# Quarter-size output stores, reordered first projection tile and delayed spills in an SSM plus mixture-of-LoRA kernel

**Profile.** One profiled execution on the slowest core, in us unless ns is written; L12 is line 12 of the kernel. 1 busy time (PEld: TensorE's weight loads), 2 busy tenths in 40 slices (PEclk: granted clock), 3 DMA queues, 4 the chain that ended last, 5 costly groups with the idle time before them and its releaser, 6 DMA issues.

```text
span 1474.5 us, 13267 instructions; the slowest of 8 cores (1458.4 to 1474.5 us)
## 1 busy us (share of the span) xinstructions
PE 993.0 (67%) x3837; PEld 396.0 (27%) x3837; DVE 454.0 (31%) x954; ACT 193.9 (13%) x402; POOL 178.8 (12%) x221
## 2 busy tenths in 40 slices
PE   1555346676776778235487688768769719998885
PEld 0133132112221223012133233323324204443332
DVE  2022126337355459004322222132220003433332
ACT  1300012333433322000100100010010000000000
POOL 6700000441622414000000000000000000000000
PEclk9855558878888989667688788778879959999998
DMA  7300006848738229985000200020033274667776
GB/s 129 124 0 1 7 1 235 285 137 255 251 113 265 87 86 231 188 211 168 1 0 0 115 0 1 0 114 0 0 62 54 85 176 194 243 245 268 242 259 227
DMA packets 25520, 186.59 MB, mean 127 GB/s; under 512 B 7592, under 2 KB 8361, under 8 KB 12522
## 3 DMA queue, kind: packets, MB, share of 16 engines
q1 hardware_dynamic: 9274, 84.52, 16.2%
q0 software_dynamic: 12720, 34.11, 13.6%
q10 hardware_dynamic: 3456, 67.11, 12.2%
HBM read 119.15 MB, written 83.89 MB: 138 GB/s over the span
## 4 chain that ended last, share of the span: by engine, by line
PE 36%; DMA 28%; DVE 11%; issue 9%; POOL 6%; another core or an unknown queue 5%; ACT 4%; DVEq 1%; ACTq 0%; POOLq 0%; SPq 0%
PE psA L978 15%; DMA XF<-xsp_f 13%; DMA xsp_b<-U 6%; POOL sqs L272 3%; DMA Bt_hi<-bt_in 3%; PE psA L1066 3%; PE ps L823 2%; DMA U<-u_in 2%; DVE cvt L727 1%; DVE sqs L817 1%; PE psX L870 1%; PE psA L711 1%; DMA xsp_f<-U 1%; PE psS L688 1%
## 5 line engine op out<-in xcount | busy, mean ns | idle before, releaser
L978 PE MATMUL psA<-X,At_sb 128*128 128x512 bf16 x1024 | 252.9, 410 | 0.0
L1066 PE MATMUL psA<-htl_b,Bt_hi 128*128 128x512 bf16 x512 | 137.1, 391 | 41.8 <-DMA Bt_hi<-bt_in 41.8
L1073 DVE SCALAR_TENSOR_TENSOR XF<-psA,XF 128x512 f32<-128x512 f32 x128 | 88.0, 691 | 203.6 <-PE psA L1066 116.8
L1066 PE MATMUL psA<-htl_a,Bt_lo 128*128 128x512 bf16 x512 | 137.3, 392 | 17.2 <-DVE XF L1073 17.2
L978 PEld LDWEIGHTS psA<-X,At_sb 128*128 128x128 bf16 x1024 | 105.8, 105 | 139.1 <-issue 39.5
L272 POOL TENSOR_TENSOR sqs<-ubf 128x512 bf16<-128x512 bf16 x128 | 131.0, 1055 | 48.3 <-PE ps L277 30.3
L264 PE MATMUL ps<-ubf,sumw 128*128 128x512 bf16 x128 | 60.7, 474 | 71.3 <-ACT ubf L259 71.3
L732 DVE TENSOR_TENSOR U<-U,cvt 128x512 f32<-128x512 f32 x128 | 89.9, 702 | 13.7 <-DVE cvt L727 0.5
L259 ACT CAST ubf<-U 128x512 bf16<-128x512 f32 x128 | 73.0, 615 | 152.8 <-PE ps L264 45.1
L711 PE MATMUL psA<-ln1w,cm_T 128*128 128x512 bf16 x320 | 92.0, 386 | 0.0
L727 DVE TENSOR_TENSOR cvt<-psA,Rb 128x512 f32<-128x512 f32 x128 | 87.5, 684 | 5.3 <-PE psA L717 5.1
(11 more groups left out here) (228 smaller groups left out, 690.0 us busy)
## 6 DMA issues: line engine op xcount, KB each, us to landing
U<-u_in SPq DMA_DIRECT2D x16, 2048.0 KB, 9.2
xsp_f<-U ACTq DMA_DIRECT2D x16, 2048.0 KB, 12.1
XF<-xsp_f SPq DMA_DIRECT2D x32, 1024.0 KB, 5.6
y_out<-XF ACTq DMA_DIRECT2D x8, 4096.0 KB, 17.2
xsp_b<-U POOLq DMA_DIRECT2D x16, 1024.0 KB, 12.5
X<-xsp_b SPq DMA_DIRECT2D x3, 4096.0 KB, 12.4
At_sb<-at_in POOLq DMA_DIRECT2D x32, 256.0 KB, 49.3
X<-xsp_b SPq DMA_DIRECT2D x2, 2048.0 KB, 10.9
```

Source lines behind the costliest of these rows:

```text
L978: P.op("tensor", lambda e, kr=kr, db=db, pb=pb, xb=xb: e.matmul(psA.ap()[:, pb * 512:(pb + 1) * 512], At_sb.ap()[:, db * 1024 + kr * 128:d ...
L1066: P.op("tensor", lambda e, d=d, kbo=kbo, kb=kb, pb=pb, s1=s1, bt=bt: e.matmul(psA.ap()[:, pb * 512:(pb + 1) * 512], bt.ap()[:, kbo * DM + ...
L1073: P.op("vector", lambda e, dd=dd, pb=pb, xf=xf: e.scalar_tensor_tensor(xf.ap()[:, dd * 512:(dd + 1) * 512], psA.ap()[:, pb * 512:(pb + 1) ...
```

**Starting point.**

- time, median of 3: 1474.58 us (1474.52 to 1480.46)
- profiled execution: its time / span of its slowest core: 1476.14 / 1474.5 us
- spans of the 8 cores: 1458.4 to 1474.5 us
- TensorE matmul busy: 993.0 us (67%)
- VectorE / ScalarE / GpSimd busy: 454.0 / 193.9 / 178.8 us
- DMA: 186.59 MB, mean 127 GB/s

**Computes.**

```python
# x: (2, 8192, 4096) f32, rows are independent
def attn(u):                       # long convolution along the last axis, L = 4096
    K = s4_kernel(...)             # from a 64-state DPLR system
    y = irfft(rfft(u, n=2*L) * rfft(K, n=2*L), n=2*L)[..., :L]
    return y + D[0] * u

def ffn(x):                        # 64 rank-16 experts, top 16 by score
    scores = x @ Wr.T
    top_vals, top_idx = top_k(scores, 16)
    G = zeros(N, 64); G[n, top_idx] = softmax(top_vals)
    h = einsum('nd,krd->nkr', x, A)            # 4096 -> 1024
    out = einsum('nkr,kdr->nd', h * G[:, :, None], B)   # 1024 -> 4096
    return out * 2.0

x = x + attn(layernorm(x))
x = x + ffn(layernorm(x))
```

**Change tried.** Three edits. In the last supertile of stage 1 the spills of quarters 2 and 3 wait, on their queues, until the second half of `At_sb` has landed. In supertile 0 of stage 2 the first four groups `kr` run one after the other, each in its own PSUM bank; then come their four gate products, and then all 8 steps of the next supertile's statistics. In stage 3 the 4 MB store of a step becomes four stores of 1 MB, each started when its own four output blocks are done; the loads' wait for the stores counts accordingly.

```diff
             if c % 2 == 1:
                 q = c // 2
                 P.wait("scalar", "v_xe", vxe_b + 8 * (q + 1))
+                if s == 3 and q >= 2:
+                    P.wait("scalar", "at2", 16 * 16)
                 P.dma("scalar", lambda e, s=s, buf=buf, q=q: e.dma_start(
                     out=bass.AP(xsp_f, s * 128 * 16384 + q * 4096, [[16384, 128], [1, 4096]]),
                     in_=buf.ap()[:, q * 4096:(q + 1) * 4096]), "spf")
                 P.wait("gpsimd", "v_xe", vxe_b + 8 * (q + 1))
+                if s == 3 and q >= 2:
+                    P.wait("gpsimd", "at2", 16 * 16)
                 P.dma("gpsimd", lambda e, s=s, buf=buf, q=q: e.dma_start(
                     out=bass.AP(xsp_b, s * 128 * 16384 + q * 4096, [[16384, 128], [1, 4096]]),
                     in_=buf.ap()[:, q * 4096:(q + 1) * 4096]), "spb")
...
-        for kr in range(8):
+        kr_start = 0
+        if s == 0:
+            kr_start = 4
+            for kr in range(4):
+                if kr == 3:
+                    P.wait("tensor", "gq", gq_done[0])
+                for db in range(NBLK):
+                    P.op("tensor", lambda e, kr=kr, db=db, xb=xb: e.matmul(
+                        psA.ap()[:, kr * 512:(kr + 1) * 512],
+                        At_sb.ap()[:, db * 1024 + kr * 128:db * 1024 + (kr + 1) * 128],
+                        blk_ap(xb, db), start=(db == 0), stop=False))
+                P.op("tensor", lambda e, kr=kr: e.matmul(
+                    psA.ap()[:, kr * 512:(kr + 1) * 512],
+                    A1row.ap()[0:1, kr * 128:(kr + 1) * 128],
+                    nm2.ap()[0:1, 0:512],
+                    start=False, stop=True), inc="t_h")
+            for kr in range(4):
+                if kr >= 1:
+                    P.wait("tensor", "s_gp", kr)
+                P.op("tensor", lambda e, kr=kr: e.matmul(
+                    psS.ap()[:, :], rghx.ap()[64:128, kr * 128:(kr + 1) * 128],
+                    ghx.ap()[64:128, 0:512], start=True, stop=True), inc="t_gr")
+                P.wait("scalar", "t_gr")
+                if kr >= 2:
+                    P.wait("scalar", "v_ht", kr - 1)
+                P.op("scalar", lambda e, kr=kr: e.copy(
+                    grep.ap()[:, (kr % 2) * 512:(kr % 2 + 1) * 512],
+                    psS.ap()[:, :]), inc="s_gp")
+                P.wait("vector", "t_h")
+                P.wait("vector", "s_gp")
+                P.op("vector", lambda e, kr=kr: e.tensor_mul(
+                    htl_ap(kr, 0, 512),
+                    psA.ap()[:, kr * 512:(kr + 1) * 512],
+                    grep.ap()[:, (kr % 2) * 512:(kr % 2 + 1) * 512]), inc="v_ht")
+            for _ in range(8):
+                if nxt_steps:
+                    nxt_steps.pop(0)()
+
+        for kr in range(kr_start, 8):
...
+            if s == 0 and kr == 4:
+                P.wait("tensor", "v_ht", 3)
...
                 elif kr == 5:
+                    if s == 0:
+                        P.wait("tensor", "v_ht", 4)
                     sx_r2 = emit_chain2(s + 1, nb2)
...
         if s2 >= 2:
-            P.wait("sync", "yd", 16 * (s2 - 1))
+            P.wait("sync", "yd", 64 * (s2 - 1))
...
-        dstap = bass.AP(y_out, s1 * 128 * (NBLK * F1) + g * 8192, [[NBLK * F1, 128], [1, 8192]])
-        P.wait("scalar", "v_y")
-        P.dma("scalar", lambda e, dstap=dstap, xf=xf: e.dma_start(out=dstap, in_=xf.ap()[:, :]), "yd")
-
-    P.wait("scalar", "yd", 16 * NS3)
-    P.wait("sync", "yd", 16 * NS3)
+        for q in range(4):
+            dstap = bass.AP(y_out, s1 * 128 * (NBLK * F1) + g * 8192 + q * 2048,
+                            [[NBLK * F1, 128], [1, 2048]])
+            P.wait("scalar", "v_y", 16 * s2 + 4 * (q + 1))
+            P.dma("scalar", lambda e, dstap=dstap, xf=xf, q=q: e.dma_start(
+                out=dstap, in_=xf.ap()[:, q * 2048:(q + 1) * 2048]), "yd")
+
+    P.wait("scalar", "yd", 64 * NS3)
+    P.wait("sync", "yd", 64 * NS3)
```

**Effect.** Run time went down by 2.6%.

| | before | after |
|---|---|---|
| time, median | 1478.26 us | 1440.47 us |
| ratio, 95% interval | | 0.9744 (0.9727 to 0.9762) |
| profiled execution: time / span | 1476.14 / 1474.5 us | 1440.15 / 1438.5 us |

What follows compares the result with a forecast made beforehand. It took the output loop to be held by its loads, and the stage boundary by saturated DMA. Savings of 23 (last stage), 6 (boundary) and 7 (first projection tile) sum to 36, so 1474.6 becomes 1438 us, between 1422 and 1457.

Steps and rivals of the forecast that it cites:

- the largest term: Last stage: quarter stores started while the step still computes save 23 us, 16 in the loop and 7 in the tail.
- The loop of the last stage: Stage-3 output loop: loads wait for the store two steps back; quarter stores free a buffer some 8 us earlier, saving 16 us.
- 8 MB must move in 27.6 us: Stage-3 loop: loads and stores together need about 300 GB/s against an average of 256, so not all waiting goes.
- The tail: After the last output tile: the lone 13 us store becomes a quarter store of about 5 us, 7 us saved.
- The strongest opposite case: Stage 3 and boundary: 1 MB transfers pair at 9.5 us, 38 us a step; chunk 7 costs 6; about 1497 us.
- The stage boundary: Before stage 2: holding two f32 spills brings the weights perhaps 12 us earlier; net 6 us saved.
- two things that eat part of this: Stage boundary: chunk 7's tail, moved behind ScalarE's wait, and the remaining bf16 spills reduce the gain to net 6 us.
- The first projection tile: Start of stage 2: 60.3 us become 30 of matmuls, 5 of gating and 17 of squares; 7 us saved.

**Why the prediction was right.**

The forecast was 1438 us from 1474.6, made of 23 us in the last stage, 6 at the stage boundary and 7 in the first projection tile; measured were 1440.47 us and a saving of 37.8 us. The main cause of the outcome is the last stage: with the four 1 MB stores put in alone the kernel took 0.9827 of its time before, 25.7 us less, two thirds of the whole. The places and the sum were right, but the reason given for the largest term holds only in part, and some errors cancel.

- **The loop of the last stage, forecast 16 us, measured 18.6** (241.6 to 223.0 us, median of the cores). The step was that each load of a buffer waits for the store two steps back, and that stores started during the step free the buffer some 8 us earlier. At the start of the loop this holds: the loads of the third step began 41.9 us after the loop's start before and 33.8 after. But the wait was there only at the start. Before, the loads of the third step waited for a store on all eight cores, those of the fourth on four, later ones on none: they followed one another without a gap, and the step's 4 MB store made one piece of four slow (15.5 to 19.3 us on the slowest core). That piece is the third or fourth of a buffer and not the first, as the prediction had it. With small stores a piece takes 6.9 us on average instead of 8.0, and the last step's loads begin 26 us earlier than before: about 9 of these stem from the early start, the rest from the faster pieces, which the prediction did not price by themselves. So the 16 us came out near for a reason that it had only half.
- **Both halves are needed.** With the same four stores issued only at the step's end, pieces took 6.7 us, but the stores, one behind the other, took 25.6 us instead of the single one's 17.7, the loads waited for them in nearly every step, and the loop went back to 237.2 us.
- **Where it was too cautious.** It held that 8 MB must move in 27.6 us, so that some wait would stay. On the slowest core TensorE was busy 221.8 of 222.3 us while DMA moved only 272 GB/s and a step's loads took 31 us. They need not keep pace: the loads of the first two steps wait for no store, the others begin earlier than before, and eight steps use that lead up only near the end, if at all. On this core it ran out at 1400 us, 32 us before the loop's end, and cost 0.4 us. The margin is thin: with the small stores alone one core's pieces took 8.1 us and its loop 232 us, and in three of the other runs with early stores one or two cores lost as much.
- **Part of those 18.6 us is clock.** TensorE's busy time for the same matmuls fell from 226.9 to 221.9 us, and its granted clock over the loop rose from 0.96 to 0.99 (medians of the cores; 230.3 to 221.8 us and 0.95 to 0.99 on the slowest). On the slowest core the clock in the 100 us from 1300 us on was 0.93 before and 1.00 after. The other 13 us are waits for loads. Whether the clock rose because these waits went was not tried.
- **The tail, forecast 7 us, measured 8.0** (13.2 to 5.2). The last store is a quarter.
- **The strongest opposite case did not come.** It had loads and stores of 1 MB at 9.5 us each; on the slowest core's chain they took 6 to 9. The Trainium skill, "DMA: Bandwidth & Descriptors", section "Issuing engines are not separate DMA queues", says that transfers started by different engines interleave on the same 16 DMA engines. The trace agrees: a load piece of 4.6 to 6.2 us alone takes 7.7 us on average beside stores.
- **The stage boundary, forecast 6 us net, measured 7.4** (165.2 to 157.8 us); with the wait taken out the kernel lost about 8 us. The weights came 14 us earlier by the median, forecast 12, but the forecast named two things that eat part of this, and one was wrong. The last convolution chunk, stuck 51 us behind ScalarE's wait, costs nothing: with its casts moved ahead the weight sums came 17 us earlier and stage 2 no sooner. The other is right: the held f32 spills run beside the second bf16 piece, which then takes 20.2 us instead of 13.1, and the second half of the input waits for it. Holding them longer moved the delay on: the piece took 13.5 us and the load behind it 16.7 instead of 11.0. In the 32 us from the weights' landing on, DMA was busy nearly all the time (a share of 0.95, 284 GB/s), so order alone brings little more.
- **The first projection tile, forecast 7 us, measured 4 to 5**: this is the mis-sized term. Its parts, 30 of matmuls, 5 of gating and 17 of squares, make 52 us of 60.3, which would be 8 and not 7. The 17 is what 32 squares take at the full clock earlier in the kernel before; the rows named for it show no such duration. In its new place the block follows the four gate products, between which TensorE waits, the granted clock is 0.50, and it takes 19.8 us. Gating took 6.5 us, not 5.

So the terms were 2.6 and 1.0 us too low in the last stage, 1.4 too low at the boundary and 3 too high in the tile. That the sum came within 2 us is in part luck: these errors cancel in part, and the largest term rests on a wait that was gone after the loop's first steps.

**What to carry to other kernels.**

When a loop's loads and stores share the DMA engines, cut the store and start its first part as soon as that part is done: cutting it without starting it earlier brought next to nothing here, and both together 26 us. Before pricing such a wait, look at each step's first load: whether it starts when a store lands or when the load before it does tells which of the two holds it. A load rate below the compute rate can still hide completely if the loop is short and loads can get ahead, so compare the lead with the deficit per step times the steps, not rate with rate. Price a block of short, dependent matmuls by what TensorE did just before it, since the same block took 17 us in one place and, on most cores, 20 in another.

**What the runs showed of the hardware.**

A block of 32 squares and their sums ran at 1.05 us a pair and a granted clock of 1.00 right after the 16 score matmuls (672 to 688 us in the kernel before, and at the same place in the changed one). After the gate products of the changed kernel, between which TensorE waits, it ran at 1.27 us a pair and 0.50 on the slowest core (753 to 776 us) and on four others. On core 3 the same block in the same place began at 1.27 us a pair and went over to 1.05 after four pairs, so the low level need not last through the block. Why it rose there and not elsewhere was not tried.

A 1 MB load beside a 4 MB store took 16 to 19 us on the slowest core, as long as the store itself (17.2 us by the median), so it got about a fifth of what was moved; beside 1 MB stores a load takes 7.7 us on the slowest core's chain. Small stores remove this unevenness even when they start late. Why the shares were so uneven was not tried.
